# The bias of a routed projection as a 65th row of the low-rank matrix, in place of one GpSimd addition per tile

## The chip, the cores and the metric

The kernel runs on one core of a Trainium2 chip. The metric is the device time of one execution in microseconds (us), as the median of several runs. A core has TensorE (PE, with its weight loads PEld), VectorE (DVE), ScalarE (ACT), GpSimd (POOL) and SyncE (SP, which here only issues DMAs). They run side by side and wait for each other through semaphores.

## What is computed

The kernel computes four residual blocks on an input of 2 x 1024 rows of 512 numbers: causal attention with 32 heads, a ternary linear layer, linear attention with decay, and last the routed projection, the only part that the change touches. Cut to that part, the reference is:

```
def _L1_ffn_ref(hidden_states, W, b, A, B, gate_w, gate_b):
    RANKS = (8, 16, 32, 64)
    out = jnp.einsum('bsd,od->bso', hidden_states, W) + b
    x = hidden_states.reshape(-1, d_in)
    scores = x @ gate_w.T + gate_b
    probs = jax.nn.softmax(scores, axis=-1)
    routing_weights, selected = jax.lax.top_k(probs, TOPK)      # TOPK = 1
    routing_weights = routing_weights / jnp.sum(routing_weights, axis=-1, keepdims=True)
    lora_outputs = jnp.stack([x @ A[:r, :].T @ B[:, :r].T for r in RANKS], axis=1)
    sel = jnp.take_along_axis(lora_outputs, selected[:, :, None], axis=1)
    final = jnp.sum(sel * routing_weights[:, :, None], axis=1)
    return out + final.reshape(bsz, seq, -1)
...
x = x + _L1_ffn_ref(_layernorm(x, axis=-1), ...)
```

Each row is normalized, multiplied by W and by the gate's matrix, and given a low-rank term through A and B whose rank (8, 16, 32 or 64) the gate picks for that row. The bias b and the old row are added.

## The kernel before, in words

The residual rows stay in SBUF as X, 16 tiles (TILES) of 128 rows by 512 numbers. The last stage is `routed_ffn` (L1940 to L2222). It has no scheduler: each engine has its own program, written out by hand, and the engines meet at semaphores. Its matrices are turned by TensorE at the start and split into a high and a low part (`w_hi`, `w_lo`), 580 columns in all: 512 of W, 64 of A and 4 of the gate. B, turned, is `lb_T`, 64 rows of 512 numbers.

Then TensorE runs a loop over steps s (L2193). A step with s below 16 does this, and I call it step s:

- the main product of tile s, 24 matmuls of 290 columns (L2207) in two halves of 12. Before the first, TensorE waits for `lo_done` of tile s, and for `masked` and `added` of tile s - 2, since the PSUM banks `ps_a` and `ps_b` are used in turn by even and odd tiles;
- between the halves, `turn_lora` of tile s - 2 (L2191): the masked low-rank activations are transposed;
- after the second half, `transpose_x` of tile s + 2 (L2178), four transposes that wait for the normalized rows `xn` (`normed`);
- the low-rank product of tile s - 2 (L2221): `lora_T` (64 rows, 128 columns) times `lb_T` (64 rows, 512 columns), full fp32. In the trace this is two matmul records and two weight loads.

ScalarE turns the transposed rows into `xT_hi` (L2042), takes the exponentials of the gate's softmax (L2047) and copies the transposed low-rank activations into `lora_T` (L2055). VectorE, in its iteration s (L2136), does the following in this order: `xT_lo` of tile s + 1 (L2142); the gate's logits and maximum of tile s - 1 (L2083, L2084), which wait for `projected`; `finish` of tile s - 3 (L2132), which adds the low-rank product to X; a reciprocal (L2087); `add_products` of tile s - 1 (L2123, L2125), which adds both halves of the main product to X; the probabilities, the maximum and the weights (L2090 to L2098); `normalize` of tile s + 2 (L2117), which writes `xn` and counts up `normed`; the three small products `keep` (L2104), 128 x 1 each; and the four scalings that write the masked activations `lora` and count up `masked` (L2110).

GpSimd has one task in this stage: for each tile, after `normed` of that tile, it adds the bias to X in place (L2016), and `add_products` waits for that (`biased`, L2122):

```
pool.wait_ge(normed, t + 1)
nc.gpsimd.tensor_tensor(X[:, t, :], X[:, t, :], bias[:, :], ALU.add).then_inc(biased, 1)
```

The bias is loaded once at the start, repeated over the 128 partitions (L2002). SyncE stores two finished tiles at a time (L2007).

Of the kernel before, what the change touches and what calls it, by code (L numbers as in the profile page):

```python
# [23 lines left out]
ALU = mybir.AluOpType  # L24
# [3 lines left out]
P = 128  # L28
BATCH, SEQ, DIM = 2, 1024, 512
TILES = BATCH * SEQ // P  # L30
# [1909 lines left out]
def routed_ffn(nc, banks, X, w_raw, a_raw, lb_raw, raw_in, b_dram, gate_b_dram, out_dram, stats_in, ident_f):  # L1940
# [5 lines left out]
    with ExitStack() as ctx:  # L1946
        core = Core(nc, ctx)
        MAX_R, NR = RANKS[-1], len(RANKS)
# [2 lines left out]
        REST = DIM - HALF  # L1951
        w_hi = core.sb("ffn1_w_hi", [P, KC, COLS], F32R)
        w_lo = core.sb("ffn1_w_lo", [P, KC, COLS], F32R)
        lb_T = core.sb("ffn1_lb_T", [MAX_R, DIM])
        bias = core.sb("ffn1_bias", [P, DIM])
        gate_b = core.sb("ffn1_gate_b", [P, NR])
        mu = core.sb("ffn1_mu", [P, TILES])
        rstd = core.sb("ffn1_rstd", [P, TILES])
# [10 lines left out]
        other = core.sb("ffn1_other", [P, 2, NR])  # L1969
        keep = core.sb("ffn1_keep", [P, 2, NR])  # L1970
        lora = core.sb("ffn1_lora", [P, 2, MAX_R])
        lora_T = core.sb("ffn1_lora_T", [MAX_R, 2, P])
        ps_xT, ps_a, ps_b, (ps_l, ps_lT) = banks[0:2], banks[2:4], banks[4:6], banks[6:8]

        bias_in = core.sem("ffn1_bias_in")
# [3 lines left out]
        lb_done = core.sem("ffn1_lb_done")  # L1979
        normed = core.sem("ffn1_normed")  # L1980
# [8 lines left out]
        lora_kept = core.sem("ffn1_lora_kept")  # L1989
        lora_done = core.sem("ffn1_lora_done")  # L1990
        added = core.sem("ffn1_added")
        biased = core.sem("ffn1_biased")
        finished = core.sem("ffn1_finished")
        stored = core.sem("ffn1_stored")
        ROUTE = 11
# [3 lines left out]
        with nc.Block() as block:  # L1999
            @block.sync  # L2000
            def _(sp):
                sp.dma_start(bias[:, :], b_dram.unsqueeze(0).broadcast_to([P, DIM])).then_inc(bias_in, 16)  # L2002
                sp.dma_start(gate_b[:, :], gate_b_dram.unsqueeze(0).broadcast_to([P, NR])).then_inc(bias_in, 16)
                out_v = out_dram.rearrange("b (t p) d -> p (b t) d", p=P)
                for t in range(0, TILES, 2):
                    sp.wait_ge(finished, t + 2)
                    sp.dma_start(out_v[:, t:t + 2, :], X[:, t:t + 2, :]).then_inc(stored, 16)  # L2007
                sp.wait_ge(stored, 16 * TILES // 2)

            @block.gpsimd  # L2010
            def _(pool):
                pool.wait_ge(bias_in, 32)
                for t in range(TILES):

                    pool.wait_ge(normed, t + 1)
                    nc.gpsimd.tensor_tensor(X[:, t, :], X[:, t, :], bias[:, :], ALU.add).then_inc(biased, 1)  # L2016

            def w_columns(w, n):

# [8 lines left out]
            @block.scalar  # L2028
            def _(act):
                ln_scalar(act)  # L2030
                for n in range(KC + 1):
                    act.wait_ge(turned, n + 1)
                    nc.scalar.copy(w_columns(w_hi, n), w_bank(n)).then_inc(w_hi_done, 1)  # L2033
                act.wait_ge(turned, KC + 2)
                nc.scalar.copy(lb_T[:, :], ps_lT[0:MAX_R, :]).then_inc(lb_done, 1)
                for s in range(-1, TILES + 2):
                    t = s + 1
                    if t < TILES:
                        act.wait_ge(transposed, t + 1)
                        if t >= 2:  # L2040
                            act.wait_ge(projected, t - 1)
                        nc.scalar.copy(xT_hi[:, t % 2, :], ps_xT[t % 2][:, :]).then_inc(hi_done, 1)  # L2042
                    t = s - 1
                    if 0 <= t < TILES:
                        i = t % 2
                        act.wait_ge(route, ROUTE * t + 2)
                        nc.scalar.activation(expd[:, i, :], logit[:, i, :], ACT.Exp, bias=neg_max[:, i, :],  # L2047
                                             accum_out=total[:, i, :]).then_inc(exp_done, 1)
                    t = s - 2
                    if t >= 0:  # L2050
                        i = t % 2
                        act.wait_ge(lora_turned, t + 1)
                        if t >= 2:
                            act.wait_ge(lora_done, t - 1)
                        nc.scalar.copy(lora_T[:, i, :], ps_lT[0:MAX_R, 0:P]).then_inc(lora_kept, 1)  # L2055

            @block.vector
            def _(dve):
# [60 lines left out]

                def add_products(t):  # L2120
                    i = t % 2
                    dve.wait_ge(biased, t + 1)  # L2122
                    dve.tensor_tensor(X[:, t, 0:HALF], X[:, t, 0:HALF], ps_a[i][:, 0:HALF], ALU.add  # L2123
                                      ).then_inc(added, 1)
                    dve.tensor_tensor(X[:, t, HALF:DIM], X[:, t, HALF:DIM], ps_b[i][:, 0:REST], ALU.add  # L2125
                                      ).then_inc(added, 1)
# [9 lines left out]
                for s in range(-1, TILES + 1):  # L2136
                    t = s + 1
# [6 lines left out]
                    t = s - 1  # L2144
# [8 lines left out]
            @block.tensor  # L2153
            def _(pe):
                pe.wait_ge(raw_in, 64)
                for n in range(KC + 1):
                    if n >= 2:
                        pe.wait_ge(w_done, n - 1)
                    bank = w_bank(n)
                    for c in range(KC):  # L2160
                        if n < KC:
                            mm = pe.transpose(bank[:, c, :], w_raw[:, n, c * P:(c + 1) * P], ident_f[:, :])  # L2162
                        else:
                            rows = MAX_R + NR
                            mm = pe.transpose(bank[:, c, :], a_raw[:, c * P:(c + 1) * P], ident_f[0:rows, 0:rows])  # L2165
                    mm.then_inc(turned, 1)
                for c in range(KC):
                    mm = pe.transpose(ps_lT[0:MAX_R, c * P:(c + 1) * P], lb_raw[:, c, :], ident_f[:, :])
                mm.then_inc(turned, 1)

                def transpose_x(t):
                    pe.wait_ge(normed, t + 1)
                    if t >= 2:
                        pe.wait_ge(lo_done, t - 1)
                    else:
                        pe.wait_ge(w_done, KC + 1)
                    for c in range(KC):
                        mm = pe.transpose(ps_xT[t % 2][:, c * P:(c + 1) * P], xn[:, t % 2, c * P:(c + 1) * P],  # L2178
                                          ident_f[:, :])
                    mm.then_inc(transposed, 1)  # L2180

                transpose_x(0)
                transpose_x(1)
                pe.wait_ge(lb_done, 1)

                def turn_lora(t):
                    if t >= 0:
                        pe.wait_ge(masked, NR * (t + 1))
                        if t >= 1:
                            pe.wait_ge(lora_kept, t)  # L2190
                        pe.transpose(ps_lT[0:MAX_R, 0:P], lora[:, t % 2, :], ident_f[:, :]).then_inc(lora_turned, 1)  # L2191

                for s in range(TILES + 2):  # L2193
                    t = s
                    if t < TILES:
                        pe.wait_ge(lo_done, t + 1)
                        if t >= 2:

                            pe.wait_ge(masked, NR * (t - 1))
                            pe.wait_ge(added, 2 * (t - 1))  # L2200
                        for ps, a in ((ps_a[t % 2], 0), (ps_b[t % 2], HALF)):
                            if a:
                                turn_lora(t - 2)
                            n = 0
                            for x, w in passes((xT_hi, xT_lo), (w_hi, w_lo)):
                                for c in range(KC):
                                    mm = pe.matmul(ps[:, 0:HALF], x[:, t % 2, c * P:(c + 1) * P], w[:, c, a:a + HALF],  # L2207
                                                   start=(n == 0), stop=(n == 3 * KC - 1))
                                    n += 1
                        mm.then_inc(projected, 1)  # L2210
                        if t + 2 < TILES:
                            transpose_x(t + 2)
                    else:
                        turn_lora(t - 2)
                    t = s - 2
                    if t >= 0:
                        pe.wait_ge(lora_kept, t + 1)
                        if t >= 1:

                            pe.wait_ge(finished, t)  # L2220
                        pe.matmul(ps_l[:, :], lora_T[:, t % 2, :], lb_T[:, :], start=True, stop=True  # L2221
                                  ).then_inc(lora_done, 1)  # L2222
# [154 lines left out]
```

## Time and profile before

| what | us |
|---|---|
| median of 3 runs | 3120.35 |
| lowest and highest of them | 3117.82, 3122.42 |
| the profiled execution's own time | 3120.49 |
| its span, from first to last instruction | 3118.7 |
| PE busy, PEld busy | 2967.0, 2358.2 |
| DVE, ACT, POOL busy | 1589.4, 1436.3, 1413.0 |
| start of the routed projection in the span | 3002.4 |

Times in the rows further on are microseconds from the start of the span. The profiled execution took 1.8 us more than its span, which is work around the first and the last instruction. The routed projection is the last 116 us of 3119. So the shares of the whole span say little about it, and it has to be read in a window of its own. "PEclk" is the TensorE clock that was granted, as a share of 2.4 GHz.

### The profile page before, as it was taken

The numbers are of one execution on the slowest core, as the hardware profiler recorded it, in microseconds if no ns is written. First come the engines' busy times: TensorE is split into PE (matmuls) and PEld (weight loads), VectorE is DVE, ScalarE is ACT, GpSimd is POOL, SyncE is SP. The second block draws the span as 40 slices with busy tenths as digits, with TensorE's granted clock in tenths as the row PEclk, the third lists the DMA queues.
The fourth block names the chain that finished last, engine by engine and source line by source line (L and its number), as shares of the span: only waits on it lengthen the run. The fifth ranks groups of instructions, "written<-read, shape, count | busy, mean of one in ns | idle before, by whom it ended". The sixth has DMA issues, their size and how long they took to land. (4 is left out here: it accounts for less than half of the span.)

```text
span 3118.7 us, 54423 instructions
## 1 busy us (share of the span) xinstructions
PE 2967.0 (95%) x18200; PEld 2358.2 (76%) x18200; DVE 1589.4 (51%) x2742; ACT 1436.3 (46%) x2510; POOL 1413.0 (45%) x1243
## 2 busy tenths in 40 slices
PE   7799999989999999999999998999999999999958
PEld 6444444448888888888888887888888888888856
DVE  6677777716633444443444446433444443444468
ACT  5266666644444444444444443444444444444421
POOL 5411111123455555555455554555555555455531
PEclk9799999989999999999999998999999999999969
DMA  4411212011111111111111111111111111111121
GB/s 142 118 27 27 39 27 38 16 32 45 55 47 44 37 45 42 37 47 51 37 44 44 37 64 65 40 51 44 37 44 44 37 44 49 42 42 46 60 79 55
DMA packets 102712, 149.58 MB, mean 48 GB/s; under 512 B 24228, under 2 KB 44452, under 8 KB 102376
## 3 DMA queue, kind: packets, MB, share of 16 engines
q1 hardware_dynamic: 102632, 148.52, 16.3%
q8 instruction: 49, 0.80, 0.1%
q14 instruction: 31, 0.25, 0.0%
HBM read 129.74 MB, written 18.35 MB: 47 GB/s over the span
## 5 line engine op out<-in xcount | busy, mean ns | idle before, releaser
L1869 PE MATMUL bank<-l_xC,l_w_T 128*128 128x512 f32 x2304 | 561.7, 392 | 0.0
L1869 PEld LDWEIGHTS bank<-l_xC,l_w_T 128*128 128x128 f32 x2304 | 427.8, 188 | 88.0
L1869 PE MATMUL bank<-l_xT,l_w_T 128*128 128x512 f32 x1728 | 453.0, 400 | 6.6 <-DVE l_gT L1762 6.6
L798 DVE TENSOR_REDUCE att_max<-bank 128x1 f32<-128x640 f32 (+6 forms) x352 | 346.0, 1025 | 115.6 <-PE bank L838 112.3
L761 ACT ACTIVATE att_exp<-bank 128x512 f32<-128x512 f32 x576 | 322.3, 597 | 176.1 <-PE bank L853 170.0
L1762 DVE TENSOR_TENSOR l_kT<-bank,l_qT 128x512 f32<-128x512 f32 x128 | 88.6, 692 | 576.5 <-PE bank L1869 576.5
L1838 PEld LDWEIGHTS bank<-l_v_T,l_xT 128*128 128x128 f32 x3072 | 375.3, 190 | 7.4 <-issue 5.0
L1838 PE MATMUL bank<-l_v_T,l_xT 128*128 128x256 f32 x3072 | 376.6, 285 | 4.4 <-PEq L1022 2.7
L1869 PEld LDWEIGHTS bank<-l_xT,l_w_T 128*128 128x128 f32 x1728 | 310.3, 188 | 69.7 <-DVE l_gT L1762 12.7
L1884 PE MATMUL bank<-l_o_T,l_y_hi 128*128 128x512 f32 x1024 | 323.8, 392 | 0.0
L1604 POOL TENSOR_TENSOR l_qd<-l_qT,l_q_decay 128x1024 f32<-128x1024 f32 x64 | 151.9, 2374 | 371.9 <-ACT l_qT L1667 371.9
L742 POOL TENSOR_SCALAR_AFFINE_SELECT att_exp<-att_exp 128x512 f32<-128x512 f32 x128 | 78.9, 634 | 449.7 <-ACT att_exp L761 449.7
L1614 POOL TENSOR_TENSOR l_sq_sum<-l_sq_sum,l_sq 128x512 f32<-128x512 f32 x128 | 164.9, 1288 | 189.8 <-ACT l_sq L1680 189.8
L1573 POOL TENSOR_TENSOR l_w_T<-l_sums,l_w_T 128x1024 fp32r<-128x1024 f32 x96 | 230.8, 2404 | 38.3 <-ACT l_w_T L1640 38.1
L853 PE MATMUL bank<-att_QT,att_KT 99*128 99x512 bf16 (+3 forms) x768 | 214.4, 334 | 19.8 <-ACT att_exp L761 11.4
L835 PE MATMUL bank<-att_KT,att_QT 96*128 96x512 bf16 (+3 forms) x768 | 207.2, 347 | 27.1 <-PEq L84 12.9
L1809 DVE TENSOR_TENSOR l_acc<-l_acc,bank 128x512 f32<-128x512 f32 x256 | 169.8, 686 | 106.6 <-PE bank L1884 101.8
L1884 PEld LDWEIGHTS bank<-l_o_T,l_y_hi 128*128 128x128 f32 x1024 | 192.3, 188 | 39.3
L1650 ACT ACTIVATE l_v<-bank 128x256 f32<-128x256 f32 x256 | 98.3, 384 | 241.7 <-PE bank L1838 241.7
L1884 PE MATMUL bank<-l_o_T,l_y_lo 128*128 128x512 f32 x512 | 199.4, 389 | 0.0
L1838 PE MATMUL bank<-l_sc,l_v 128*128 128x128 f32 x1024 | 190.4, 278 | 9.1 <-POOL l_qd L1604 9.1
L1573 POOL TENSOR_TENSOR l_w_T<-l_w_raw,l_w_T 128x512 fp32r<-128x512 f32 x192 | 191.2, 1011 | 0.0
(281 smaller groups left out, 5065.3 us busy)
## 6 DMA issues: line engine op xcount, KB each, us to landing
l_w_raw<-in_L_attn_qkv_w SPq DMA_DIRECT2D x196, 256.0 KB, 2.8
l_w_raw<-in_L_attn_gate_w SPq DMA_DIRECT2D x66, 256.0 KB, 2.7
l_o_raw<-in_L_attn_out_w SPq DMA_DIRECT2D x33, 512.0 KB, 3.5
query_parts<-att_exp SPq DMA_DIRECT2D x48, 128.0 KB
att_QT<-query_parts SPq DMA_DIRECT2D x16, 384.0 KB, 5.6
X<-x_rows SPq DMA_DIRECT2D x3, 2048.0 KB, 13.5
X<-in_L_attn_x SPq DMA_DIRECT2D x4, 1024.0 KB, 10.2
att_QT<-query_parts SPq DMA_DIRECT2D x16, 256.0 KB, 5.6
```

Of the source, the lines that this page charges most:

```text
L761: nc.scalar.activation(E[:, U % RING, j, :], ps_t[i % 2], ACT.Exp, scale=SCALE).then_inc(e_ready, 1)
L798: dve.tensor_reduce(mx[:, g % 2, heads[0]:heads[-1] + 1, q], columns(slot, q, len(heads), step), AX_X, ALU.max).then_inc(s_read, 1)
L835: mm = pe.matmul(flat[:, to + a:to + b], QT[0:STACK, g % KEPT, j, q * P:(q + 1) * P], KT[0:STACK, g % KEPT, a:b], start=True, stop=not dia ...
L853: mm = pe.matmul(ps_t[i % 2][:, a:b], KT[:, g % KEPT, key * P:(key + 1) * P], QT[:, g % KEPT, j, q * P:(q + count) * P], start=True, stop= ...
L1573: nc.gpsimd.tensor_tensor(low, src, split_of(event, 0)[1], ALU.subtract).then_inc(sems.split_lo, 1)
L1604: nc.gpsimd.tensor_tensor(qd[:, :].rearrange("p (c n) -> p c n", n=P), qT[:, h, :].rearrange("p (c n) -> p c n", n=P), buf.q_decay[:, h, : ...
L1614: nc.gpsimd.tensor_tensor(sq_sum[:, half(event[2])], sq_sum[:, half(event[2])], sq[:, :], ALU.add).then_inc(sems.sq_added, 1)
L1650: nc.scalar.activation(v[:, event[1], :], ps_p[p_bank(event)][:, 0:HP * P], ACT.Silu).then_inc(sems.p_read[p_bank(event)], 1)
L1809: dve.tensor_tensor(acc[:, t, :], acc[:, t, :], ps_p[t % NP_][:, :], ALU.add).then_inc(sems.p_read[t % NP_], 1)
L1838: mm = pe.matmul(out, lhs, rhs, start=(n == 0), stop=(n == len(pairs) - 1))
L1869: mm = pe.matmul(ps_p[p_bank(event)][:, :], w[:, SLOT[pair], LEFT[i], P * c:P * c + P], quarter(i, x, xc, c), start=(n == 0 and i in (1, 6 ...
L1884: mm = pe.matmul(ps_p[t % NP_][:, :], y[:, h, chunk(t)], w[:, h, :], start=(h == 0 and n == 0), stop=(h == 1 and n == 2))
```

## The change

`lb_T` gets a 65th row, and the bias is loaded into it, one row of 512 numbers. `lora_T` gets a 65th row too, for both of its buffers, and GpSimd sets it to one at the start. The low-rank matmul then contracts over 65 rows and its product holds the bias. GpSimd's 16 additions go, and VectorE's wait for them. The tile `bias` goes from SBUF. TensorE waits for the bias row and the ones once, before its loop. ScalarE's copies write the first 64 rows as before. No instruction is put in another order on any engine.

```
-        lb_T = core.sb("ffn1_lb_T", [MAX_R, DIM])
-        bias = core.sb("ffn1_bias", [P, DIM])
+        lb_T = core.sb("ffn1_lb_T", [MAX_R + 1, DIM])
...
-        lora_T = core.sb("ffn1_lora_T", [MAX_R, 2, P])
+        lora_T = core.sb("ffn1_lora_T", [MAX_R + 1, 2, P])
...
-                sp.dma_start(bias[:, :], b_dram.unsqueeze(0).broadcast_to([P, DIM])).then_inc(bias_in, 16)
+                sp.dma_start(lb_T[MAX_R:MAX_R + 1, :], b_dram.unsqueeze(0)).then_inc(bias_in, 16)
...
-                pool.wait_ge(bias_in, 32)
-                for t in range(TILES):
-
-                    pool.wait_ge(normed, t + 1)
-                    nc.gpsimd.tensor_tensor(X[:, t, :], X[:, t, :], bias[:, :], ALU.add).then_inc(biased, 1)
+                nc.gpsimd.memset(lora_T[MAX_R:MAX_R + 1, :, :], 1.0).then_inc(ones_set, 1)
...
-                nc.scalar.copy(lb_T[:, :], ps_lT[0:MAX_R, :]).then_inc(lb_done, 1)
+                nc.scalar.copy(lb_T[0:MAX_R, :], ps_lT[0:MAX_R, :]).then_inc(lb_done, 1)
...
-                        nc.scalar.copy(lora_T[:, i, :], ps_lT[0:MAX_R, 0:P]).then_inc(lora_kept, 1)
+                        nc.scalar.copy(lora_T[0:MAX_R, i, :], ps_lT[0:MAX_R, 0:P]).then_inc(lora_kept, 1)
...
-                    dve.wait_ge(biased, t + 1)
...
                 pe.wait_ge(lb_done, 1)
+                pe.wait_ge(bias_in, 32)
+                pe.wait_ge(ones_set, 1)
```

## Rows read from the trace of the kernel before

**Rows 1.** Busy time in windows of the loop: PE, PEld, DVE, ACT, POOL, clock, DMA, GB/s
```profile
3060.00:3070.00 10.00, 8.81 (x51) 6.38 (x50) 9.51 (x35) 2.08 (x6) 2.53 (x2) 1.00 0.14 52
3090.00:3100.00 10.00, 8.81 (x51) 6.40 (x50) 9.52 (x35) 1.98 (x6) 2.53 (x2) 1.00 0.12 43
```
**Rows 2.** Chain that ended last, its first and last step: start, us, what
```profile
3034.76 1.80 PE bank L2207 x12
3036.56 0.11 PE bank L2191
3036.67 1.60 PE bank L2207 x12
3038.28 0.51 PE bank L2178 x4
3038.79 1.05 PE bank L2221 x2
3039.84 0.58 issue
...
3099.05 1.85 PE bank L2207 x12
```
**Rows 3.** Timeline of one loop step: start, us, engine, line, operation [idle before]
```profile
3063.26 0.52 DVE L2110 TENSOR_SCALAR ffn_lora<-bank,ffn_keep 128x8 f32<-128x8 f32 x3
3063.69 0.68 DVE L2142 TENSOR_TENSOR ffn_xT_lo<-bank,ffn_xT_hi 128x512 fp32r<-128x512 f32 x1
...
3063.87 0.78 PE L2207 MATMUL bank<-ffn_w_hi,ffn_xT_hi 128*128 128x290 f32 x4 [0.58 <-issue]
...
3066.85 0.54 DVE L2117 TENSOR_SCALAR ffn_xn<-X,ffn_mu,ffn_rstd 128x512 f32<-128x512 f32 x1
...
3067.44 0.66 PE L2178 MATMUL bank<-identity_f,ffn_xn 128*128 128x128 f32 x4
3067.47 1.26 POOL L2016 TENSOR_TENSOR X<-X,ffn_bias 128x512 f32<-128x512 f32 x1 [4.60 <-DVE ffn_xn L2117]
3067.49 1.45 DVE L2104 TENSOR_TENSOR ffn_keep<-ffn_keep,ffn_other 128x1 f32<-128x1 f32 x2
...
3068.14 0.58 ACT L2042 CAST ffn_xT_hi<-bank 128x512 fp32r<-128x512 f32 x1 [2.02 <-PE bank L2178]
...
3069.55 0.68 DVE L2142 TENSOR_TENSOR ffn_xT_lo<-bank,ffn_xT_hi 128x512 fp32r<-128x512 f32 x1
```
**Rows 4.** Timeline at the end of the loop, where GpSimd is idle
```profile
3102.33 0.35 DVE L2104 TENSOR_TENSOR ffn_keep<-ffn_keep,ffn_other 128x1 f32<-128x1 f32 x2
3102.55 0.29 PEld L2221 LDWEIGHTS bank<-ffn_lb_T,ffn_lora_T 64*128 64x128 f32 x2 [0.16 <-issue]
3102.56 1.12 PE L2221 MATMUL bank<-ffn_lb_T,ffn_lora_T 64*128 64x512 f32 x2
...
3103.61 0.57 PEld L2207 LDWEIGHTS bank<-ffn_w_hi,ffn_xT_hi 128*128 128x128 f32 x4 [0.76 <-issue]
```
**Rows 5.** An earlier stage: L1829, its shortest, median and longest
```profile
L1829 DVE TENSOR_TENSOR l_rms<-l_rms x2: 168/674/1179, 1875.9 to 2985.0; 128x8 f32<-128x8 f32 x2
```
**Rows 6.** Timeline, GpSimd at that same time
```profile
2977.58 9.82 POOL L1620 TENSOR_TENSOR X<-X,l_acc_back 128x512 f32<-128x512 f32 x8
```
**Rows 7.** Timeline of the loop's start, steps 1 and 2
```profile
3024.72 1.46 DVE L2104 TENSOR_TENSOR ffn_keep<-ffn_keep,ffn_other 128x1 f32<-128x1 f32 x2
...
3026.98 1.31 PE L2207 MATMUL bank<-ffn_w_hi,ffn_xT_hi 128*128 128x290 f32 x4 [1.65 <-issue]
```
**Rows 8.** Windows of 1 us around step 2: columns as in Rows 1
```profile
3025.00:3026.00 1.00, 0.33 (x4) 0.09 (x1) 0.99 (x1) 0.59 (x1) 0.97 (x1) 1.00 0.00 0
3026.00:3027.00 1.00, 0.02 (x1) 0.05 (x1) 0.94 (x6) 0.00 (x0) 0.00 (x0) 0.62 0.00 0
...
3032.00:3033.00 1.00, 1.00 (x6) 1.00 (x6) 0.66 (x4) 0.00 (x0) 0.00 (x0) 0.50 0.00 0
3033.00:3034.00 1.00, 1.00 (x7) 0.77 (x6) 0.00 (x0) 0.25 (x1) 0.00 (x0) 0.96 0.00 0
```
**Rows 9.** Timeline of the stage's start: the bias load, and the wait's place
```profile
3002.38 0.35 SPq L2002 DMA_DIRECT2D ffn_bias<-in_L_ffn_b  x1
...
3010.45 0.58 ACT L2035 COPY ffn_lb_T<-bank 64x512 f32<-64x512 f32 x1 [0.47 <-PE bank L2168]
...
3013.54 0.98 PEld L2207 LDWEIGHTS bank<-ffn_w_hi,ffn_xT_hi 128*128 128x128 f32 x4 [1.01 <-issue]
```
**Rows 10.** Timeline, the smallest GpSimd operation near
```profile
2970.42 0.74 POOL L968 TENSOR_TENSOR l_sums<-l_w_raw 128x256 f32<-128x256 f32 x1 [0.17 <-POOL l_w_T L1573]
```

More of the change, by code:

```diff
@@ L1991, in routed_ffn @@
         added = core.sem("ffn1_added")
-        biased = core.sem("ffn1_biased")
+        ones_set = core.sem("ffn1_ones_set")
         finished = core.sem("ffn1_finished")
```

## The prediction

> **What bounds the kernel now.** The page's table of busy time says "TensorE, 95%", but that is a mean over four stages, and the change touches only the last 116 us. So I read windows of that stage first. In the loop's steady part the clock is at full, VectorE is busy 9.5 us of 10, and TensorE 8.8 [rows 1]. The engine without slack is VectorE.
>
> The chain of waits says where TensorE loses its time. A step is 1.80 + 0.11 + 1.60 + 0.51 + 1.05 us of matmuls, 5.08 us with rounding, and then 0.58 us of "issue" before the next step's first matmul [rows 2]. That label means that the profile names no one to wait for. The timeline names it: the last of VectorE's four scalings (L2110) ends at 3063.78, and the first L2207 starts at 3063.87 [rows 3]. So TensorE waits for `masked`, and the loop has VectorE's period: from one L2142 to the next, 3069.55 - 3063.69 = 5.86 us [rows 3]. Over the whole steady part, step 3 starts at 3034.76 and step 14 at 3099.05 [rows 2], which is 11 steps in 64.29 us (ten of 5.86, and the first of 5.67).
>
> Now look inside VectorE's 5.86 us. The last two `keep` products are 128 x 1, one number per partition, and take 1.45 us together while GpSimd's bias addition (1.26 us) starts 0.02 us before them [rows 3]. The same two take 0.35 us where GpSimd is idle [rows 4]. An earlier stage has the same pair of cases: L1829, 128 x 8, takes 168 ns once and 1179 ns the other time [rows 5], and the long one, at 2985.0, lies within eight GpSimd additions that run from 2977.58 to 2987.40 [rows 6]. So while GpSimd adds from SBUF to SBUF, a small VectorE product of two SBUF operands waits until the addition ends. The bias costs VectorE 1.45 - 0.35 = **1.10 us a tile**, although it runs on another engine. It starts at that very moment each time because `normalize`, which releases it, stands right ahead of the `keep` products.
>
> **The change part by part.**
>
> *GpSimd's 16 additions go.* VectorE's work in an iteration falls from 5.86 to 4.76 us. That is less than TensorE's 5.08, so VectorE no longer bounds the loop, and the gain is cut off by what is late next. Two rings compete:
>
> - TensorE's own work, 5.08 us a step [rows 2]. In that step the next one's weights and inputs were ready.
> - A ring through three engines: from L2142 to the end of L2117, 3067.39 - 3063.69 = 3.70 us of VectorE work in which GpSimd never ran; 0.05 to the transposes; 0.66 of transposes; 0.04 to ScalarE; 0.58 for `xT_hi`; some 0.02 back to L2142 [rows 3]. The sum is 5.05 us. It exists because L2142 of tile s + 1 stands ahead of everything else in VectorE's iteration, and its input is transposed only after `normalize` of the iteration before.
>
> The two are equal within the rounding, and I take the larger, 5.08. The steady part becomes 11 x 5.08 = 55.88 us, so 64.29 - 55.88 = **8.4 us** go. As a bound for how much the two rings might disturb each other, I take 0.15 us a step more (5.23), a quarter of the present gap of 0.58; then 6.8 us go. This is an estimate, since the trace has no step in which they meet.
>
> *Step 2 starts earlier.* It too waits for `masked`, behind the stretched products at 3024.72, and starts at 3026.98 after 1.65 us of idle time [rows 7]. Without the stretch it starts 1.1 us earlier. What that is worth hangs on the clock. TensorE was almost idle from 3025.3 to 3027, the granted clock fell from 2.4 to 1.2 GHz within 3026 to 3027 and came back only at about 3033 [rows 8], so step 2 took 3034.76 - 3026.98 = 7.78 us in place of about 5.1 [rows 2, 7]. If the drop comes as long and as early in the step, **1.1 us** go. If it keeps its place in time, the earlier start puts about 0.5 us of work in front of it, and about 0.5 us go. If it doesn't come, up to 1.1 + 7.78 - 5.1 = 3.8 us go. I take 1.1, since the idle time before step 2 shrinks to 0.5 us but the transposes alone still make step 1's end thin, and keep 0.5 and 3.8 for the range.
>
> *The end.* From step 14 on no bias addition ran beside VectorE and its products took 0.35 us [rows 4]; TensorE set the time there. Nothing changes.
>
> *The 65th row of the matmul.* L2221 keeps its columns (512) and its count. It takes 3103.61 - 3102.56 = 1.05 us to the next step's first weight load [rows 4]; that is on TensorE's ring. Its price with 65 rows isn't in this trace. From below I bound it with the idle times of the weight loads beside it: 0.16 us before it, and 0.76 - 0.58 = 0.2 us after it at the most, if it were to overlap with its neighbours as L2207's do; so it could fall by 0.3 us. The ring of 5.05 then binds, and in steps 2, 14, 15 and the tail about 1 us would go in all. From above, a whole second product, 1.05 us more, is a rival below. I take no change, as the nearest row, of the same columns, type and operands, has one row less. The Trainium skill, page "TensorEngine Tiling (Array Packing)", section "Key Properties", says that changing the tiling mode drains TensorE, and its list of configurations has a mode of 64 rows but none of 65; by that rule the drain on both sides of L2221 would go, and the sum would be about 1 us better than mine. The trace would agree if the weight load of L2207 began before the second L2221 ended; at 3103.61 it began together with its first matmul, without that overlap.
>
> *The ones, the bias load, and TensorE's new waits.* GpSimd's one memset runs at about 3002.4, and its value is needed after 3010.45, when `lb_T` is copied [rows 9]. Its duration is bounded by 0 and by 0.74 us, the smallest addition nearby [rows 10]; cover is 8 us. If it held up VectorE's layer norm scalings, which run then, 0 to 0.74 us could be lost, once; I take 0, because one row of 256 numbers is small beside 128 rows. The bias load is issued where it was (3002.38) with 1/128 of the bytes. VectorE already waited for it, before the loop's routing; TensorE's wait stands before 3013.54 [rows 9], 11 us after the issue. Behind that wait all of TensorE is queued, so if the load were late the whole loop would be.
>
> *The wait for `biased` goes*, at no gain: the addition ends 1.26 us after `normalize` of the same tile, two iterations ahead of its use.
>
> **The sum.** 8.4 + 1.1 + 0 = 9.5 us. The profiled execution took 3120.49 us, which is 0.14 above the median of the runs, so **3111.0 us**.
>
> **The rivals.**
>
> A. *The drop of the clock goes or shortens.* For it: less idle time before step 2. Against: the half-empty stretch of step 1 stays. Gain 10.6 to 12.5 us with the shorter L2221, so about 3108.5.
>
> B. *The rings disturb each other.* VectorE's iteration has 0.3 us of slack and the ring of 5.05 none to speak of; a `masked` that is late again would leave a gap. Gain 5 to 7.5 us, about 3114.5.
>
> C. *The stretched products aren't GpSimd's doing*, but a wait that the profile counts as busy. Against it stand two pairs of rows in two stages [rows 3 to 6]. Gain 0, 3120.5.
>
> D. *Slower: 65 rows cost TensorE a second product.* If full fp32 above 64 rows needed twice the time, L2221 would take 1.05 us more. TensorE's ring would be 6.13 us, over the present 5.86: the steady part would take 67.4 us, 3.1 more, and steps 2, 14, 15 and the tail 1.05 each, 4.2 more, less 1.1 for the early start. That is 6.2 us slower, 3126.7. It decides from 0.78 us more per product (5.86 - 5.08). Against it: the matmul's weight load shows 128 columns and its moving side 512 columns; neither changes.
>
> **How the numbers follow.** A measurement of this kernel can tell about 0.2% from no change, 6.2 us. My forecast (3109.8 to 3113) has a chance of 0.58; A 0.18; B 0.14, of which a third lies under 6.2 us; C 0.05; D 0.02; 0.03 is left for mishaps such as a late bias load, a third of it slower. The chance of faster is 0.58 + 0.18 + 0.09 = 0.85; of slower 0.02; 0.13 remains for within 0.2%. The range reaches from A's gain and the runs' own spread to B's middle: 3107 to 3114.5.
>
> **What would show it.** Both L2104 pairs at 0.35 us throughout; GpSimd with one instruction in this stage; L2142 to L2142 at 5.05 to 5.15 us; DVE under 9.5 us in 10 and PE above 9.5; no 0.58 of "issue" after L2221; L2221 still 1.05 us. The forecast is wrong if a gap before L2207 stays, if L2104 keeps a long case, if L2221 grows, or if the clock falls once more within the loop.

## The result, and the profile after

| | before | after |
|---|---|---|
| median of 6 runs each, us | 3118.32 | 3107.92 |
| lowest and highest, us | 3117.38, 3122.42 | 3106.23, 3108.79 |
| span of the profiled execution, us | 3118.7 | 3105.9 |

The ratio is 0.9965 with a 95% interval of 0.9954 to 0.9976: 10.4 us less between the medians, and clear of the 0.2% that a measurement can tell.

In the changed kernel the helper lines have moved up by four to six: L2207 is now L2203, L2221 is L2217, L2104 is L2099, L2142 is L2136, L2117 is L2112, and L2178 is L2172. This is a window of the loop, which answers to [rows 1], with the same columns (PE, PEld, DVE, ACT, POOL, clock, DMA, GB/s):

```profile
3060.00:3070.00 10.00, 9.57 (x63) 8.09 (x62) 9.04 (x40) 2.47 (x8) 0.00 (x0) 1.00 0.14 50
```

GpSimd is empty. VectorE has fallen from 9.5 to 9.04 of 10 us although more steps pass in that time, and TensorE has risen from 8.8 to 9.57. Neither is full now. What sets the pace then is told by the chain of waits (start, us, what), which in the steady part before was nothing but TensorE and "issue" [rows 2]:

```profile
3059.32 0.47 DVE ffn_xn L2112
3059.79 0.04 issue
3059.84 0.67 PE bank L2172 x4
3060.51 0.02 issue
3060.53 0.59 ACT ffn_xT_hi L2037
3061.13 0.02 issue
3061.15 0.69 DVE ffn_xT_lo L2136
...
3064.39 0.47 DVE ffn_xn L2112
```

It walks once per step round `normalize`, the transposes, `xT_hi` and `xT_lo`, from 3059.32 to 3064.39: 5.07 us. That is the ring through three engines which the prediction had summed to 5.05. The `keep` products are off it and never stretched again. Their row, against one of 1273 ns at the longest before (shortest, median, longest in ns):

```profile
L2099 DVE TENSOR_TENSOR ffn_keep<-ffn_keep,ffn_other x32: 158/159/161, 3023.4 to 3098.3; 128x1 f32<-128x1 f32 x32
```

The timeline of one step shows who waits now; it answers to [rows 3]:

```profile
3064.91 0.66 PE L2172 MATMUL bank<-identity_f,ffn_xn 128*128 128x128 f32 x4 [0.21 <-DVE ffn_xn L2112]
3064.95 0.35 DVE L2099 TENSOR_TENSOR ffn_keep<-ffn_keep,ffn_other 128x1 f32<-128x1 f32 x2
3065.30 0.30 PEld L2217 LDWEIGHTS bank<-ffn_lb_T,ffn_lora_T 65*128 65x128 f32 x2
...
3065.40 1.02 PE L2217 MATMUL bank<-ffn_lb_T,ffn_lora_T 65*128 65x512 f32 x2
...
3066.07 0.65 PEld L2203 LDWEIGHTS bank<-ffn_w_hi,ffn_xT_hi 128*128 128x128 f32 x4 [0.47 <-issue]
3066.10 0.86 PE L2203 MATMUL bank<-ffn_w_hi,ffn_xT_hi 128*128 128x290 f32 x4
```

TensorE's gap of 0.58 us ahead of L2207 is gone, and one of 0.21 us stands ahead of the transposes, for `xn`. And the next weight load begins at 3066.07, 0.67 us after the low-rank product's start and 0.35 us before its row ends at 3066.42. With 64 rows it began 1.05 us after the product's start, 0.07 us before the row's end [rows 4]. The end of a matmul row is modelled by the profile, so the starts carry this reading, not the overlap.

Where did the time between the two profiled executions go? The sum goes by the first matmul of a step, from [rows 2, 7, 9] and, in the changed kernel, these rows of the timeline:

```profile
3001.04 0.26 SPq L2001 DMA_DIRECT2D ffn_lb_T<-in_L_ffn_b  x1
...
3024.52 1.00 PE L2203 MATMUL bank<-ffn_w_hi,ffn_xT_hi 128*128 128x290 f32 x4 [0.54 <-issue]
...
3030.36 1.10 PE L2203 MATMUL bank<-ffn_w_hi,ffn_xT_hi 128*128 128x290 f32 x4
...
3086.40 0.86 PE L2203 MATMUL bank<-ffn_w_hi,ffn_xT_hi 128*128 128x290 f32 x4
```

| stretch | before | after | less by |
|---|---|---|---|
| start of the span to the stage's first DMA | 3002.38 | 3001.04 | 1.34 |
| to step 2 | 24.60 | 23.48 | 1.12 |
| step 2 to step 3 | 7.78 | 5.84 | 1.94 |
| step 3 to step 14 | 64.29 | 56.04 | 8.25 |
| step 14 to the end of the span | 19.65 | 19.50 | 0.15 |
| span | 3118.7 | 3105.9 | 12.8 |

The first line lies before any changed instruction: it is the spread from run to run, which for the kernel before reaches from 3117.38 to 3122.42 us. So 11.5 us belong to the stage. The step from 3030.36 measures 5.32 us where the ten behind it measure 5.06 to 5.08, so the border between the third and the fourth line is uncertain by some 0.25 us. The third line holds two things: the step is shorter, as all are, and the clock. The clock fell in the changed kernel too, but later in the work and for half as long (windows of 1 us, columns as above; the clock is the third number from the end):

```profile
3024.00:3025.00 1.00, 0.48 (x3) 0.51 (x4) 0.78 (x4) 0.59 (x1) 0.00 (x0) 0.94 0.00 0
3025.00:3026.00 1.00, 1.00 (x6) 1.00 (x5) 0.55 (x3) 0.38 (x2) 0.00 (x0) 0.50 0.00 0
...
3028.00:3029.00 1.00, 1.00 (x8) 1.00 (x8) 0.89 (x6) 0.00 (x0) 0.00 (x0) 0.85 0.00 0
```

How much of the 1.94 us is the clock can be estimated from two runs further on in whose traces it stayed at 1.00. There step 2 takes 5.75 us in the kernel before with TensorE's idle time filled (3025.21 to 3030.96), and 4.97 us in the changed kernel with an idle GpSimd write (3025.12 to 3030.09). Against these the fall cost 7.78 - 5.75 = 2.03 us before and 5.84 - 4.97 = 0.87 us after. So about 1.2 us of the third line are the clock (0.9 if the border lies 0.25 us later), and 0.8 us are the shorter step. This is an estimate, since the two runs aren't the same kernels.

### The profile page after: what moved, and what is told of

It reads as the page before. It is cut to its first block and busy times, and to the rows that moved or that the text cites. A ratio compares the mean times of both kernels' runs of the same rounds, so it can differ in the third digit from the quotient of the medians.

```text
span 3105.9 us, 54408 instructions
## 1 busy us (share of the span) xinstructions
PE 2959.8 (95%) x18200; PEld 2357.1 (76%) x18200; DVE 1575.3 (51%) x2742; ACT 1436.9 (46%) x2510; POOL 1392.7 (45%) x1228
```

## The experiments

The theory to test: GpSimd's addition costs time because VectorE's small products stand still while it runs, and the loop then falls back on the ring through `normalize`. Against it stood the matmul of 65 rows, the wait for `biased`, and the clock. The runs were made in three series: the first four sections below are the first, the next two (64 rows, and the ring) the second, and the one on the clock the third. The kernel before measured 3118.36 us in the first, 3119.4 in the second and 3118.3 in the third, and each ratio is to the kernel before of the same series.

### The addition without its purpose

```
 after, plus, per tile:
+                    pool.wait_ge(normed, t + 1)
+                    nc.gpsimd.tensor_tensor(idle_b[:, :], idle_a[:, :], idle_a[:, :], ALU.add).then_inc(ones_set, 1)
...
```

> The changed kernel, and GpSimd again adds 128x512 numbers from SBUF to SBUF once per tile, released by normed, but on tiles of its own that nobody reads or waits for. Theory (the addition holds up VectorE's small products of two SBUF operands while it runs): the two keep products take 1.45 us again in steps 2 to 13, step to step goes from 5.07 back to some 5.86 us, and the time is 3115 to 3118 us, all but 1 us or so of the gain lost. Rival (the gain came from the wait for biased or from the matmul with 65 rows): 5.07 us a step and 3108 us, as the changed kernel.

Measured: 3113.99 us, ratio to before 0.9987 (0.9977 to 0.9996). The timeline of one step, from its first matmul to the next step's:

```profile
3031.36 0.78 PE L2212 MATMUL bank<-ffn_w_hi,ffn_xT_hi 128*128 128x290 f32 x4 [0.42 <-issue]
...
3034.97 1.09 DVE L2108 TENSOR_TENSOR ffn_keep<-ffn_keep,ffn_other 128x1 f32<-128x1 f32 x2
3035.02 1.04 POOL L2019 TENSOR_TENSOR ffn_idle_b<-ffn_idle_a 128x512 f32<-128x512 f32 x1 [4.47 <-DVE ffn_xn L2121]
...
3036.87 0.78 PE L2212 MATMUL bank<-ffn_w_hi,ffn_xT_hi 128*128 128x290 f32 x4 [0.42 <-issue]
```

The stretch is back with an addition that nobody waits for, so neither the wait for `biased` nor the matmul made it. It is smaller than I had expected, and by just the right amount: this addition reads one tile twice and takes 1.04 us in place of 1.26, the pair takes 1.09 in place of 1.45, and the step is 5.51 us (3036.87 less 3031.36), which is 4.76 + 1.09 - 0.35 to within 0.01. The price was expected wrongly (5.86 us a step and 3115 to 3118 us), the mechanism rightly: the product that is held ends when the addition ends. Here that is the second product. The first starts 0.05 us before the addition and takes 0.16 us, as always; the longest of the 32 records takes 905 ns:

```profile
L2108 DVE TENSOR_TENSOR ffn_keep<-ffn_keep,ffn_other x32: 158/160/905, 3024.1 to 3103.5; 128x1 f32<-128x1 f32 x32
```

In the kernel before, the addition started 0.02 us ahead of the pair [rows 3]. The longest of its 32 records is 1273 ns and their median 160, so there one product of a pair is held for the whole addition and the other still takes its 0.16 us. The pair costs 1.45 us: the addition's 1.26 and one product behind it.

### The 65 rows without the rest

```
 before, with lora_T and lb_T of MAX_R + 1 rows, and
+                nc.gpsimd.memset(lora_T[MAX_R:MAX_R + 1, :, :], 0.0).then_inc(ones_set, 1)
+                nc.gpsimd.memset(lb_T[MAX_R:MAX_R + 1, :], 0.0).then_inc(ones_set, 1)
```

> The kernel before, with GpSimd's additions, but with lora_T and lb_T of 65 rows, the 65th zero in both. Theory: VectorE bounds the loop as before, 5.86 us a step, and the shorter tail of L2221 only widens TensorE's gap in the steady part from 0.58 to some 0.8 us; 0 to 1.5 us faster than before, 3117 to 3118.5 us. Rival (the 65th row itself brings much of the gain): 3 us or more faster, and steps under 5.7 us.

Measured: 3117.83 us, ratio 0.9999 (0.999 to 1.0009). In its timeline:

```profile
3036.01 1.02 PE L2227 MATMUL bank<-ffn_lb_T,ffn_lora_T 65*128 65x512 f32 x2
3037.82 0.77 PE L2213 MATMUL bank<-ffn_w_hi,ffn_xT_hi 128*128 128x290 f32 x4 [0.78 <-issue]
...
3043.68 0.78 PE L2213 MATMUL bank<-ffn_w_hi,ffn_xT_hi 128*128 128x290 f32 x4 [0.78 <-issue]
```

5.86 us a step, as expected, and TensorE's gap 0.78 us in place of 0.58. The 65th row makes the matmul's tail 0.2 us shorter, and while VectorE bounds, that only widens the gap.

### The addition as it was, a moment later

```
 before
                     pool.wait_ge(normed, t + 1)
+                    if t >= 3:
+                        pool.wait_ge(masked, NR * (t - 2))
                     nc.gpsimd.tensor_tensor(X[:, t, :], X[:, t, :], bias[:, :], ALU.add).then_inc(biased, 1)
```

> The kernel before, bias additions and 64 rows as they were, but each addition from tile 3 on also waits for masked of the tile that VectorE has in work, so that it starts after the keep products and runs beside L2142 and the logits, which have one SBUF operand at most. Theory (only products of two SBUF operands wait): keep pair 0.35 us, VectorE's other rows unchanged, a step of 5.07 to 5.1 us, 3109 to 3111 us: nearly the whole gain without the 65th row. Rival (GpSimd slows whatever VectorE does beside it): other VectorE rows grow by 1.1 us in sum, 5.86 us a step, 3117 to 3119 us.

Measured: 3108.04 us, ratio 0.9968 (0.9957 to 0.998). The timeline, where GpSimd is busy beside VectorE:

```profile
3039.73 1.28 POOL L2018 TENSOR_TENSOR X<-X,ffn_bias 128x512 f32<-128x512 f32 x1 [3.79 <-DVE ffn_lora L2112]
3039.80 0.69 DVE L2144 TENSOR_TENSOR ffn_xT_lo<-bank,ffn_xT_hi 128x512 fp32r<-128x512 f32 x1 [0.22 <-ACT ffn_xT_hi L2044]
3040.41 0.15 DVE L2085 TENSOR_TENSOR ffn_logit<-bank,ffn_gate_b 128x4 f32<-128x4 f32 x1
...
3040.78 0.69 DVE L2134 TENSOR_TENSOR X<-X,bank 128x512 f32<-128x512 f32 x1
...
3043.61 0.35 DVE L2106 TENSOR_TENSOR ffn_keep<-ffn_keep,ffn_other 128x1 f32<-128x1 f32 x2
...
3044.80 1.28 POOL L2018 TENSOR_TENSOR X<-X,ffn_bias 128x512 f32<-128x512 f32 x1 [3.79 <-DVE ffn_lora L2112]
```

One wait gives the whole gain, a little more than I had expected: 5.07 us a step (3039.73 to 3044.80), with all 16 additions in place and 64 rows. The addition now runs beside `tensor_tensor` instructions that take one operand from PSUM and one from SBUF, and none of them takes longer than in the changed kernel, where GpSimd is idle (0.69 us for L2144 as for its L2136). So it was not the addition that was dear, but its moment.

### GpSimd as busy, but only writing

```
 after, plus, per tile:
+                    pool.wait_ge(normed, t + 1)
+                    nc.gpsimd.memset(idle_b[:, :], 0.0).then_inc(ones_set, 1)      # 128 x 1440
...
```

> The changed kernel, and GpSimd writes zeros to a tile of its own, 128 x 1440 numbers, once per tile after normed: an instruction of about 1.2 us that reads nothing. Theory as the Trainium skill has it (page SBUF - State Buffer, Who interferes with whom: a VectorE instruction with two SBUF inputs contends with a GpSimd instruction that reads SBUF, not with one that only writes): keep pair 0.35 us, 3108 us. Rival (any GpSimd instruction holds them up): keep pair about 1.4 us, 5.8 us a step, 3115 to 3118 us.

Measured: 3106.4 us, ratio 0.9963 (0.9949 to 0.9977), 1.6 us under what I had expected; in its profile the clock stayed at 1.00 in step 2.

```profile
3034.01 0.35 DVE L2105 TENSOR_TENSOR ffn_keep<-ffn_keep,ffn_other 128x1 f32<-128x1 f32 x2
3034.02 1.30 POOL L2016 MEMSET ffn_idle_b<- 128x1440 f32 x1 [3.77 <-DVE ffn_xn L2118]
```

An instruction as long as the addition, started 0.01 us after the pair, doesn't hold the pair up, though its second product starts and ends while it runs. In the idle addition the pair had also started first (3034.97 against 3035.02), and there the second product was held. This agrees with the Trainium skill (page "SBUF — State Buffer", section "Who interferes with whom"), by which a VectorE instruction with two inputs in SBUF contends with GpSimd's reads and not with its writes. A GpSimd instruction that reads one tile only was not run.

It holds for products of two tensors, not for every VectorE instruction. The trace of the kernel before has a GpSimd memset in an earlier stage, with two small VectorE instructions beside it:

```profile
1876.54 0.95 POOL L1575 MEMSET l_sq_sum<- 128x1024 f32 x1 [2.77 <-POOLq L1511]
1876.58 0.17 DVE L143 TENSOR_TENSOR l_mu<-stats 128x8 f32<-128x8 f32 x1 [0.54 <-PEq L1511]
1876.79 0.73 DVE L144 TENSOR_SCALAR l_mu<-l_mu 128x8 f32<-128x8 f32 x1
```

The TENSOR_TENSOR takes its 0.17 us, but the TENSOR_SCALAR, a multiplication by a constant, runs on until the memset has ended (1877.52 against 1877.49); L146, of the same form and size, takes 0.17 us a little later. So moving to an instruction that only writes isn't safe for every neighbour.

### The low-rank matmul on 64 rows, bias left out

```
-                        pe.matmul(ps_l[:, :], lora_T[:, t % 2, :], lb_T[:, :], start=True, stop=True
+                        pe.matmul(ps_l[:, :], lora_T[0:MAX_R, t % 2, :], lb_T[0:MAX_R, :], start=True, stop=True
```

> The changed kernel with the low-rank matmul on the first 64 rows only, so the bias is left out of the result. Theory (two rings of nearly equal length: TensorE's own with 64 rows 5.08 us, with 65 rows some 4.87; the ring through transposes, xT_hi, xT_lo and normalize 5.07): the step stays at 5.07 to 5.1 us and the time at 3108 us, the gap of 0.22 us before the transposes goes, and L2217 takes 1.05 us again in place of 0.86. Rival (the 65th row's shorter matmul is part of the gain in the steady part): a step of 5.3 us, 3110.5 us.

Measured: 3107.87 us, ratio 0.9965 (0.9952 to 0.9977), level with the changed kernel. One step of its timeline:

```profile
3057.95 0.81 PE L2203 MATMUL bank<-ffn_w_hi,ffn_xT_hi 128*128 128x290 f32 x4
...
3061.97 1.12 PE L2217 MATMUL bank<-ffn_lb_T,ffn_lora_T 64*128 64x512 f32 x2
3063.03 0.81 PE L2203 MATMUL bank<-ffn_w_hi,ffn_xT_hi 128*128 128x290 f32 x4
```

5.08 us a step (3057.95 to 3063.03) and 1.06 us from the low-rank product to the next step; no row in the loop shows a wait. With 64 rows TensorE's own ring all but fills the time that the other ring takes; the next section shows that by itself it takes 5.02 us.

### Shortening the ring

```
                         routing(t, [lambda: finish(s - 3),
-                                    lambda: add_products(t), lambda: None, lambda: normalize(s + 2)])
+                                    lambda: normalize(s + 2), lambda: None, lambda: add_products(t)])
```

On the changed kernel:

> The changed kernel with normalize and add_products exchanged on VectorE. Theory (the ring through normalize bounds the changed kernel): that ring falls by some 1.5 us, TensorE's own then bounds, 4.85 to 4.9 us a step, no gap before the transposes, about 2.3 us less in the steady part and up to 1 us at its start: 3104.5 to 3105.5 us. Rival (TensorE's own work or VectorE's sum bounds already): 5.07 us a step and 3107 to 3108 us.

Measured: 3103.9 us, ratio 0.9951 (0.9934 to 0.9967), a little under what I had expected; in the third series again, 3105.14 us, ratio 0.9958 (0.9944 to 0.9971). A window of the loop, columns as above:

```profile
3060.00:3070.00 10.00, 9.98 (x64) 8.18 (x63) 9.43 (x43) 2.65 (x9) 0.00 (x0) 1.00 0.15 55
```

TensorE is full. From its timeline, nine steps from one low-rank product to another:

```profile
3040.14 1.02 PE L2217 MATMUL bank<-ffn_lb_T,ffn_lora_T 65*128 65x512 f32 x2
...
3083.39 1.02 PE L2217 MATMUL bank<-ffn_lb_T,ffn_lora_T 65*128 65x512 f32 x2
```

That is 4.81 us a step, against 5.07. The ring had been the bound.

On the kernel with the later addition:

> The kernel with the later addition (64 rows, bias by GpSimd after masked) and the same exchange. Theory: TensorE's ring with 64 rows bounds, 5.08 us a step, so the exchange gains nothing in the steady part; 3107 to 3108 us, 2.5 us behind the 65 rows with the exchange. So this is where the 65th row is worth something. Rival (the 65th row brings nothing): 4.87 us a step, level with the other, 3105 us.

Measured: 3105.37 us, ratio 0.9959 (0.9945 to 0.9973).

```profile
3038.20 1.12 PE L2223 MATMUL bank<-ffn_lb_T,ffn_lora_T 64*128 64x512 f32 x2
...
3083.35 1.12 PE L2223 MATMUL bank<-ffn_lb_T,ffn_lora_T 64*128 64x512 f32 x2
```

Nine steps in 45.15 us, 5.02 a step. In both traces the chain of waits in the loop is TensorE's alone. So where TensorE bounds, the 65th row is worth 5.02 - 4.81 = 0.2 us a step, 2.3 us over the steady part. The two kernels differ in the additions too, but the section on the 65 rows, where nothing else differed, has the same 0.2 us in TensorE's gap. The medians of the one series lie 1.5 us apart, those of two series 0.2, so the run times don't resolve it; the traces do. The time is some 2 us under what I had expected: the exchange shortened this kernel's step too, from 5.07 to 5.02. So TensorE's own work was 5.02 us with 64 rows, not the 5.08 of the prediction, and the ring through `normalize` was the longer one with 64 rows already.

On the kernel before, alone:

> The kernel before with nothing but the exchange. GpSimd's addition is released by normalize and now starts some 0.8 us before weight times best (L2098, 128 x 1, two SBUF operands) in place of 0.02 us before the keep products. Theory: L2098 is held until the addition ends, 0.16 growing to some 0.6 us, the keep pair takes 0.35, VectorE's iteration is 5.2 to 5.3 us and bounds; 3111 to 3113 us, 6 us or so faster than before. Rival (the cost is the same wherever the addition falls): 5.86 us a step, 3118 us.

Measured: 3113.7 us, ratio 0.9982 (0.9973 to 0.9992), a little slower than expected.

```profile
3062.32 0.22 DVE L2090 TENSOR_SCALAR ffn_prob<-ffn_exp,ffn_total 128x4 f32<-128x4 f32 x1
3062.49 1.28 POOL L2016 TENSOR_TENSOR X<-X,ffn_bias 128x512 f32<-128x512 f32 x1 [4.21 <-DVE ffn_xn L2117]
3062.58 0.16 DVE L2091 TENSOR_REDUCE ffn_best<-ffn_prob 128x1 f32<-128x4 f32 x1
3062.77 0.17 DVE L2095 RECIPROCAL ffn_weight<-ffn_best 128x1 f32<-128x1 f32 x1
3062.85 0.94 DVE L2096 TENSOR_SCALAR ffn_other<-ffn_prob,ffn_best 128x4 f32<-128x4 f32 x1
3063.83 0.16 DVE L2098 TENSOR_TENSOR ffn_weight<-ffn_weight,ffn_best 128x1 f32<-128x1 f32 x1
```

The reduction and the reciprocal pass beside the addition; L2096 is held until it ends (3063.77), 0.94 us in place of 0.21. I had expected L2098 to be the one, since it has two SBUF tensors, and L2096 has one tensor and one number per partition. That is wrong: such an instruction is held as well. It isn't the number per partition from SBUF either that makes the difference. In the stage of [rows 5], the line above L1829 is a TENSOR_SCALAR with one tensor and two constants, and it is stretched beside GpSimd's additions just as L1829 is:

```profile
L1828 DVE TENSOR_SCALAR l_rms<-l_rms x2: 172/681/1190, 1875.7 to 2983.8; 128x8 f32<-128x8 f32 x2
```

So the trace of the kernel before already showed that not only products of two tensors are held. The step is 4.76 + 0.73 = 5.49 us, and the rows of its first matmuls, 5.49 to 5.50 apart, agree. The price depends on which instruction the addition meets, and how much of it is left by then.

### The clock

In the two profiled executions, before and after differed by 1.94 us in step 2, about 1.2 of it through the clock. The experiment fills TensorE's idle stretches of step 1 with products into a free bank:

```
 before                                                  (after with the exchange: 0 and 14)
+                        if t == 1:
+                            for _ in range(9):
+                                pe.matmul(ps_l[:, 0:HALF], w_hi[:, 0, 0:P], w_hi[:, 0, 0:HALF], start=True, stop=True)
                         if t + 2 < TILES:
                             transpose_x(t + 2)
+                        if t == 1:
+                            ... the same, 11 times
```

> The kernel before, and in step 1 TensorE multiplies 9 times 290 columns ahead of the transposes of tile 3 and 11 times behind them, into a bank that is free then, so that it isn't idle while it waits (1.4 and 1.65 us). It measures what the fall of the clock in step 2 is worth. Theory (the idle stretches of step 1 let the clock fall): the clock stays at 1.00 from some 3020 us on, step 2 takes 5.1 to 5.7 us in place of 7.8 until step 3, and the time is 1.5 to 2.5 us less than before, 3116 to 3117.5 us. Rival (the fall has nothing to do with them, or is rare outside the one profiled execution): no difference, 3118 to 3119 us.

> The changed kernel with normalize ahead of add_products, as before in this series (3103.9 us), and 14 products of 290 columns in step 1 behind the transposes, where TensorE was idle for 2.06 us. Theory: no fall of the clock in step 2, 1 to 1.7 us less where it fell in half of that step, 3102.5 to 3103.5 us. Rival: 3104 us, unchanged, or slower if the products run on beyond the wait that they fill.

> The same kernel as e4_normalize_first, on the same chip as the two others, for the comparison: 3103 to 3104.5 us.

Measured: 3117.68 us (ratio 0.9999, 0.999 to 1.0008) for the filled kernel before, 3102.79 (0.9954, 0.994 to 0.9967) for the filled one with the exchange, 3105.14 for that one unfilled. The first is above the range that I had expected, and the repetition too. In both filled ones the clock stays at 1.00 through step 2. But in the unfilled repetition it did too, after the same idle stretch of 2.05 us after which it had fallen in the first profile of the same kernel. Nor does the length of the idle stretch ahead of step 2 sort the other traces. The clock fell within a microsecond or so of that point after 0.54 us in the changed kernel, in the one with the later addition and in the one with 64 rows, and after 1.64 us in the one with the 65 rows alone. It didn't fall in the idle write (0.54 us), the idle addition (1.28), the later addition with the exchange (2.05) or the exchange alone (2.77). So the length of the idle stretch doesn't decide it, and that filling prevents the fall rests on two profiles. Filling is worth 0.6 us before, within the noise. What the clock does elsewhere shows in the spread: in each series the runs of the kernel before with a mean granted clock of 0.978 have a median 1.0 to 2.0 us under that of its runs with 0.976.

For the kernel with the exchange the two medians differ by 2.4 us, but the runs of the filled one reach from 3100.76 to 3106.48, so that gain isn't settled. At 3102.79 it has the lowest median measured here.

## Why the prediction was right, point by point

- *VectorE bounds the loop, and GpSimd's addition holds it up by 1.10 us a tile.* Right. Shown three ways: an idle addition brings the stretch back, a later one avoids it, and an instruction that only writes doesn't cause it. Rival C falls. The reading that only products of two SBUF operands wait was too narrow: L1828 and L2096, each with one tensor, wait too.
- *The loop falls back to 5.08 us, so 8.4 us go in the steady part.* Right in size (8.25 us, 5.07 a step). I took TensorE's ring, 5.08; it was the other one, 5.05 by my sum and 5.07 measured. TensorE's own work was 4.81 us with 65 rows, and would have been 5.02 with 64. That the step came out right although it was the other ring is luck: my 5.08 and the measured 5.07 agree for different reasons. Rival B didn't happen.
- *The 65th row changes nothing in L2221.* Wrong, and this is the term that was mis-sized: I took 1.05 us from its start to the next step's first matmul, and it is 0.70 in the changed kernel (3065.40 to 3066.10). That is 0.35 less, a little beyond my bound of 0.3. Where TensorE bounds, the same distance is 0.91 to 1.04 us, and the step is 0.2 us shorter than with 64 rows. It cost the forecast nothing in the steady part, where the other ring bounds. The rule that I weighed against the row, the Trainium skill's "TensorEngine Tiling (Array Packing)", "Key Properties", was the better guide: the sign that I had named, the weight load beginning before the product ends, is in the trace, by 0.35 us. It was weaker than I put it, since with 64 rows the load also began 0.07 us before the row's end [rows 4]. That the drain of a mode change is the cause is not shown; what is shown is 0.2 us a step between 64 and 65 rows. Rival D, a second product, falls.
- *Step 2 starts 1.1 us earlier.* Right, 1.12. *The clock falls as long and as early:* wrong for the profiled execution, where the fall was half as long, as in rival A. Step 2 came out 1.94 us shorter, some 1.2 of it the clock and 0.8 the shorter step. The runs show that the fall differs between executions of one kernel.
- *The end, the memset, the bias load, the wait for `biased`: nothing.* Right: 0.15 us in all from step 14 on. GpSimd's memset took 0.30 us, and VectorE's rows beside it stayed at 0.17 to 0.19 us.
- *The sum.* 9.5 us forecast; 10.4 between the medians, 3111.0 against 3107.92. That is in the range of 3107 to 3114.5, but under the 3109.8 to 3113 that I gave the largest chance, and nearest to rival A's 3108.5. Of the 3.1 us in between, 2.0 are the level of the runs, since the median of before was 3120.35 of the first three and 3118.32 of all six; the rest is step 2 and the spread. In the chances, the slower third of the mishaps (0.01) is missing from the 0.02 for slower.

## What to carry to other kernels

Work that is moved to GpSimd to relieve VectorE is only free while VectorE does nothing then that it can hold up. Look in the timeline for VectorE instructions of a few numbers per partition that take about a microsecond, and at what GpSimd does in that moment; a wait that shifts GpSimd's start can be worth as much as removing its work. And before summing a gain, find the next ring: here 0.79 of each tile's 1.10 us came out (5.86 - 5.07), and more needed another order on VectorE.

## What the runs showed of the hardware that I had not expected

- A VectorE TENSOR_SCALAR of 128 x 4 is held up by a GpSimd addition like a product of two tensors (0.94 us in place of 0.21), whether its scalar comes from SBUF or is a constant (L1828, 128 x 8: 1.19 us in place of 0.17). A RECIPROCAL and a TENSOR_REDUCE beside the same addition are not held (0.17 and 0.16). A GpSimd memset held a TENSOR_SCALAR (0.73 us in place of 0.17), but not the TENSOR_TENSOR ahead of it (0.17) nor the `keep` pair (0.35).
- Of two products in a row, one that starts 0.05 us before GpSimd's addition is not held, and the next one is.
- GpSimd adds a 128 x 512 fp32 tile to itself in 1.04 us and two different ones in 1.26 to 1.28.
- A 65-row fp32 low-rank product between 128-row ones costs 0.2 us less than one of 64 rows (4.81 against 5.02 us a step, and a gap of 0.78 against 0.58).
- TensorE's clock fell after an idle stretch of about 2 us in one execution of a kernel and not in the next of the same kernel.
